# A new load order, own buffers for the last sequence's state stage, and a new instruction order in a fused time-mix and channel-mix kernel

## The edit

It touches five things. In the load queue, the initial state, `wr`, the second input and `wg` move behind the first `turn`. The reduction that makes `pm_s` from the head mask moves from ahead of the first statistics into `f_centre`. `sx` and `xmix` become one tile `mixes`. In the last sequence `vexp`, the second half of the state, `sq` and `yb` lie in `mixes` in place of the tile that holds the channel mix of the sequence before; there ScalarE's value expansion waits for the gate projection and no longer for the previous output, and `b_norm2` on VectorE waits for the previous store. And the order of the steps changes on all engines; VectorE's `second` and `main` lists and GpSimd's `main` list stay as they were.

```diff
@@ -49,24 +49,24 @@
 ORDER = dict(
     tensor=dict(
         first="""
-            f_norm warm4 warm2 warm6 f_lora0 f_lora1 f_m20 warm14 f_dec1 f_m21 f_dec2 f_m22 f_k0 f_k1 f_m23 f_k2
-            f_k3 f_v0 f_m24 f_v1 f_v2 f_v3 f_r0 f_r1 f_r2 f_r3 warm8""".split(),
+            warm8 f_norm warm14 f_lora0 f_lora1 f_m20 warm6 f_m21 f_dec1 f_dec2 warm4 f_k0 f_k1 f_m22 f_k2 f_m23
+            f_k3 f_v0 f_v1 f_m24 f_v2 f_v3 f_r0 f_r1 f_r2 f_r3 warm2""".split(),
         second="""
-            b_g0 b_score0 b_g1 b_g2 f_norm b_score1 b_score2 b_score3 b_score4 b_g3 b_vtok f_lora0 f_lora1
-            b_ktok f_m20 b_kv0 b_kv1 f_dec1 f_m21 f_dec2 b_acc f_k0 f_m22 b_apply0 b_apply1 f_k1 f_k2 f_v0 f_k3
-            b_gn0 b_gn1 f_v1 f_m23 b_wo0 f_m24 b_wo1 f_v2 f_v3 f_r0 b_norm20 b_norm21 f_r1 f_r2 f_r3""".split(),
+            b_score0 b_g0 b_score1 b_score2 b_g1 b_score3 f_norm b_score4 b_g2 b_vtok b_g3 f_lora0 f_lora1
+            b_ktok b_kv0 f_m20 b_kv1 f_m21 f_dec1 f_dec2 f_m22 b_acc b_apply0 f_k0 b_apply1 f_k1 f_k2 f_v0 f_m23
+            f_k3 b_gn0 b_gn1 f_v1 f_m24 b_wo0 b_wo1 f_r0 b_norm20 f_v2 f_v3 b_norm21 f_r1 f_r2 f_r3""".split(),
         main="""
-            c_fk b_score0 c_fr0 b_score1 b_g0 c_fr1 b_score2 c_fv0 c_fv1 b_score3 b_g1 f_norm b_score4 b_g2 b_g3
-            b_vtok f_lora0 f_lora1 b_ktok f_m20 b_kv0 b_kv1 f_m21 f_dec1 f_m22 f_dec2 b_acc f_k0 f_k1 b_apply0
-            b_apply1 f_k2 f_k3 f_v0 f_v1 b_gn0 b_gn1 f_m23 b_wo0 f_m24 b_wo1 f_r0 f_v2 f_v3 f_r1 b_norm20
+            c_fk b_score0 c_fr0 b_score1 c_fr1 b_g0 b_score2 c_fv0 c_fv1 b_score3 b_g1 f_norm b_score4 b_g2 b_g3
+            b_vtok f_lora0 f_lora1 b_ktok f_m20 b_kv0 b_kv1 f_m21 f_dec1 f_dec2 f_m22 b_acc f_k0 b_apply0 f_k1
+            b_apply1 f_k2 f_v0 f_k3 f_v1 b_gn0 b_gn1 f_m23 b_wo0 f_m24 b_wo1 f_v2 f_r0 f_r1 b_norm20 f_v3
             b_norm21 f_r2 f_r3""".split(),
         last="""
-            c_fk b_score0 c_fr0 b_score1 b_g0 b_score2 c_fr1 b_score3 c_fv0 b_score4 c_fv1 b_vtok b_g1 b_g2
-            b_ktok b_kv0 b_kv1 warm14 b_acc b_g3 b_apply0 b_apply1 warm8 warm20 b_gn0 b_gn1 b_wo0 b_wo1 b_norm20
-            b_norm21""".split()),
+            c_fk b_score0 c_fr0 b_score1 c_fr1 b_g0 b_score2 b_g1 b_g2 b_score3 b_g3 b_score4 c_fv0 b_vtok c_fv1
+            b_ktok b_kv0 b_kv1 b_acc warm14 b_apply0 b_apply1 warm8 warm20 b_gn0 b_gn1 b_wo0 b_wo1 warm22
+            b_norm20 b_norm21 warm12""".split()),
     vector=dict(
         first="""
-            f_stats f_norm f_xin f_mix0 f_mix1 f_mix2 f_centre f_mix3 f_mix4""".split(),
+            f_stats f_norm f_xin f_mix0 f_mix1 f_centre f_mix2 f_mix3 f_mix4""".split(),
         second="""
             f_stats b_step1 b_mul0 f_norm f_mix1 b_step2 b_mul1 b_step4 b_red1 b_mul2 f_mix2 b_red2 b_mul3
             b_red3 b_mul4 f_xin b_gate0 b_gate1 b_step8 b_red4 f_mix0 f_mix3 b_kv b_scan b_exp b_var0 b_var1
@@ -76,32 +76,32 @@
             c_out1 b_mul3 b_red3 b_mul4 f_xin b_gate0 b_gate1 b_step8 b_red4 f_mix0 f_mix3 b_kv b_scan b_exp
             b_var0 b_var1 b_root b_nrm0 b_nrm1 b_gn b_wo0 b_xhat20 f_mix4 b_wo1 b_xhat21 b_norm2""".split(),
         last="""
-            b_step1 b_mul0 b_step2 b_mul1 b_red1 b_step4 b_mul2 b_red2 b_mul3 b_red3 b_mul4 c_out0 c_out1
-            b_step8 b_red4 b_kv b_scan b_gate0 b_exp b_var0 b_var1 b_root b_nrm0 b_nrm1 b_gate1 b_gn b_wo0 b_wo1
+            b_step1 b_mul0 b_step2 b_mul1 b_red1 b_step4 b_mul2 b_red2 b_mul3 b_red3 b_mul4 c_out0 b_step8
+            b_red4 c_out1 b_kv b_scan b_exp b_gate0 b_var0 b_var1 b_root b_nrm0 b_nrm1 b_gate1 b_gn b_wo0 b_wo1
             b_xhat20 b_xhat21 b_norm2""".split()),
     gpsimd=dict(
         first="""
-            f_mix1 f_mix2 f_sx f_mix3 f_mix4 f_stats""".split(),
+            f_stats f_mix1 f_sx f_mix2 f_mix3 f_mix4""".split(),
         second="""
-            f_stats b_prod0 b_prod1 b_prod2 b_prod3 b_prod4 b_add1 f_sx b_add2 b_add3 b_add4 b_s0 f_mix1 f_mix2
-            f_mix3 b_wo0 b_wo1 f_mix4""".split(),
+            f_stats b_prod0 b_prod1 b_prod2 b_prod3 b_prod4 b_add1 b_add2 b_s0 f_sx b_add3 b_add4 f_mix1 f_mix2
+            f_mix3 f_mix4 b_wo0 b_wo1""".split(),
         main="""
             b_prod0 f_stats b_prod1 b_prod2 b_prod3 b_prod4 b_add1 b_add2 b_add3 b_s0 f_sx b_add4 f_mix1 f_mix2
             f_mix3 b_wo0 f_mix4 b_wo1""".split(),
         last="""
-            b_prod0 b_prod1 b_prod2 b_prod3 b_prod4 b_add1 b_add2 b_add3 b_add4 b_s0 b_wo0 b_wo1""".split()),
+            b_prod0 b_prod1 b_prod2 b_s0 b_prod3 b_prod4 b_add1 b_add2 b_add3 b_add4 b_wo0 b_wo1""".split()),
     scalar=dict(
         first="""
-            f_mix1 f_norm f_mix2 f_lora0 f_lora1 f_dec1 f_dec2 f_k0 f_k1 f_v0 f_v1 f_mix3 f_r0 f_mix4 f_r1""".split(),
+            f_norm f_mix1 f_mix2 f_lora0 f_lora1 f_dec1 f_dec2 f_k0 f_mix3 f_k1 f_v0 f_v1 f_r0 f_r1 f_mix4""".split(),
         second="""
-            f_norm b_g0 b_rcopy b_g1 b_vtok f_lora0 f_lora1 b_ktok b_kv0 b_kv1 f_mix1 f_dec1 b_decays f_dec2
-            b_exp f_mix2 b_sq0 b_sq1 f_k0 b_gn f_mix3 f_mix4 f_v0 f_k1 f_v1 b_norm2 f_r0 f_r1""".split(),
+            f_norm b_g0 b_g1 b_vtok b_ktok f_lora0 f_lora1 b_kv0 b_kv1 b_decays f_dec1 b_rcopy f_mix1 b_exp
+            f_dec2 f_mix2 b_sq0 b_sq1 f_k0 f_mix3 b_gn f_v0 f_k1 f_mix4 f_v1 b_norm2 f_r0 f_r1""".split(),
         main="""
-            c_fr0 c_fk0 b_rcopy c_fr1 c_fk1 b_g0 f_norm b_g1 b_vtok f_lora0 f_lora1 b_ktok b_kv0 f_mix1 f_dec1
-            b_kv1 b_decays f_dec2 b_exp f_mix2 b_sq0 b_sq1 f_k0 f_v0 b_gn f_mix3 f_mix4 f_k1 f_v1 b_norm2 f_r0
+            c_fr0 c_fk0 b_rcopy c_fr1 c_fk1 f_norm b_g0 b_g1 b_vtok f_lora0 f_lora1 b_ktok b_kv0 b_kv1 f_mix1
+            f_dec1 b_decays f_dec2 b_exp f_mix2 f_k0 b_sq0 b_sq1 b_gn f_mix3 f_k1 f_v0 f_mix4 f_r0 f_v1 b_norm2
             f_r1""".split(),
         last="""
-            c_fr0 c_fk0 b_rcopy c_fr1 c_fk1 b_vtok b_ktok b_decays b_g0 b_kv0 b_kv1 b_exp b_sq0 b_sq1 b_g1 b_gn
+            c_fr0 c_fr1 c_fk0 b_rcopy c_fk1 b_g0 b_vtok b_ktok b_g1 b_kv0 b_kv1 b_decays b_exp b_sq0 b_sq1 b_gn
             b_norm2""".split()),
 )
@@ -145,8 +145,8 @@
         ve1 = sb("ve1", [P, T])
         rs1 = sb("rs1", [P, T])
         xnT = sb("xnT", [P, C, L + 1])
-        sx = sb("sx", [P, C, L])
-        xmix = sb("xmix", [P, 3, C, L])
+        mixes = sb("mixes", [P, 4, C, L])
+        xmix, sx = mixes[:, 0:3, :, :], mixes[:, 3, :, :]
         thA = sb("thA", [T * LORA, P])
         thB = sb("thB", [P, L])
         thR = sb("thR", [P, L])
@@ -199,6 +199,13 @@
         state = (half[:, 0:2 * NC * WS].rearrange("p (c n k) -> p c n k", c=2, n=NC),
                  vexp[:, 0:2, :, :].rearrange("p q t e -> p (q t e)").rearrange("p (c n k) -> p c n k", c=2, n=NC))
+
+
+        free = mixes[:, :, :, :].rearrange("p q c l -> p q (c l)")
+        vexp_end = free.rearrange("p q (t e) -> p q t e", t=T)
+        state_end = mixes[:, 0:2, :, :].rearrange("p q c l -> p (q c l)").rearrange("p (c n k) -> p c n k", c=2, n=NC)
+        sq_end = vexp_end[:, 2]
+        yb_end = mixes[:, 3, :, :]
         kvodd = pp[:, 0, 0:1024].rearrange("p (d c n) -> p d c n", d=S, c=C)
         decays = pp[:, 0, 1024:2048]
@@ -315,9 +322,6 @@
                     sp.dma_start(big[n][:], src).then_inc(w_loaded[n], 16)
             load_big(("wk", wk), ("wv", wv))
-            sp.dma_start(s0_s[:], s0).then_inc(w_loaded["s0"], 16)
-            load_x(1, 1)
-            load_big(("wr", wr), ("wg", wg))
             def store(b):
                 sp.wait_ge(s_["out_ready"], T * b + T)
@@ -342,7 +346,10 @@
                                      ).then_inc(s_["vp_ready"], 16)
             turn(0)
-            load_big(("wo", wo), ("fr", fr), ("fk", fk), ("fv", fv))
+            sp.dma_start(s0_s[:], s0).then_inc(w_loaded["s0"], 16)
+            load_big(("wr", wr))
+            load_x(1, 1)
+            load_big(("wg", wg), ("wo", wo), ("fr", fr), ("fk", fk), ("fv", fv))
             prime(0)
             turn(1)
             reload(2, 0)
...
@@ -869,12 +876,14 @@
                 act.wait_ge(s_["vtokT_ready"], b + 1)
                 act.wait_ge(masks_ready, 4)
-                if not first(b):
+                if last(b):
+                    act.wait_ge(s_["projg_ready"], 2 * b + 2)
+                elif not first(b):
                     act.wait_ge(s_["out_ready"], T * b)
                 for i in range(PER):
-                    if i == PER - 1 and not first(b):
+                    if i == PER - 1 and not first(b) and not last(b):
                         act.wait_ge(s_["stored"], 16 * b)
-                    ins = nc.scalar.activation(vexp[:, i, :, :].rearrange("p t e -> p (t e)"), BA, ACT.Copy,
+                    ins = nc.scalar.activation((vexp_end if last(b) else vexp)[:, i, :, :].rearrange("p t e -> p (t e)"), BA, ACT.Copy,
                                                scale=cm_s[:, i:i + 1])
                 ins.then_inc(s_["vexp_ready"], 1)
...
@@ -1018,11 +1027,6 @@
                 return ins
```

(34 more changed lines are left out.)

## The program it belongs to

```python
xn = _ln(x, ln1_w, ln1_b)
sx = _token_shift(xn, state[:, i1])
xxx = jnp.tanh((xn + sx * maa_x) @ maa_w1).reshape(b, l, 5, 1, EXTRA_MAA)
xxx = jnp.matmul(xxx, maa_w2).reshape(b, l, 5, E)
x5 = xn[:, :, None] + sx[:, :, None] * (maa_stack + xxx)
w = jnp.exp(-jnp.exp(time_decay + jnp.tanh(x5[:, :, 1] @ decay_w1) @ decay_w2))
...
r = (x5[:, :, 3] @ Wr.T).reshape(b, l, H, S)
k = (x5[:, :, 0] @ Wk.T).reshape(b, l, H, S)
v = (x5[:, :, 2] @ Wv.T).reshape(b, l, H, S)
g = jax.nn.silu(x5[:, :, 4] @ Wg.T)
...
def step(s, rkvw):
    r_t, k_t, v_t, w_t = rkvw
    a = k_t[:, :, :, None] * v_t[:, :, None, :]
    out = jnp.einsum('bhk,bhkd->bhd', r_t, u * a + s)
    return (a + w_t[:, :, :, None] * s, out)
...
_, outs = jax.lax.scan(step, s0, xs)
...
att = ((a4 - m) * jax.lax.rsqrt(var + EPS)).reshape(b, l, E) * gn_w + gn_b
x = x + att * g @ Wo.T
xn2 = _ln(x, ln2_w, ln2_b)
sx2 = _token_shift(xn2, state[:, i0])
xk = xn2 + sx2 * ffn_maa_k
xr = xn2 + sx2 * ffn_maa_r
rr = jax.nn.sigmoid(xr @ ffn_Wr.T)
kk = jnp.square(jax.nn.relu(xk @ ffn_Wk.T))
x = x + rr * (kk @ ffn_Wv.T)
```

## The kernel as it stood

| what | before |
|---|---|
| median of 3 runs (lowest to highest) | 829.23 us (826.12 to 829.98) |
| the profiled execution: its time, its span | 831.25 us, 829.4 us |
| granted TensorE clock, mean | 0.95 of full speed |
| busy: PE, DVE, POOL, ACT | 712.0, 507.1, 359.7, 316.8 us (86, 61, 43, 38%) |
| chain that ended last: PE, issue, POOL | 65%, 16%, 8% |
| `thR<-thB` DMA, median from issue to landing, 16 transfers | 2.0 us |
| `wv_s<-wv` DMA, issued at 14.64 us, from issue to landing | 6.9 us |
| `wg_s<-wg` DMA, issued at 16.83 us, from issue to landing | 13.5 us |

### Its profile

How to read it: one execution, slowest core, us unless ns; L and a number is a source line. 1 busy time by engine, 2 the same in 40 slices (tenths; PEclk the granted TensorE clock), 3 DMA queues, 4 the chain that set the end, 5 groups by cost and what they waited for, 6 DMA issues and landing times.

```text
span 829.4 us, 18177 instructions
## 1 busy us (share of the span) xinstructions
PE 712.0 (86%) x7640; PEld 500.1 (60%) x7640; DVE 507.1 (61%) x782; ACT 316.8 (38%) x602; POOL 359.7 (43%) x208
## 2 busy tenths in 40 slices
PE   4695769998799979998699979998699979988677
PEld 4583446846566556847566566747566556836543
DVE  2456844687626974587636973578636973486441
ACT  2112463217433383316533383316532383315211
POOL 1006543573355634573355633673455633671000
PEclk9698769999899999999999999999999998999789
DMA  6800000101000000101001000101000000100000
GB/s 188 350 14 13 8 2 1 51 2 34 3 28 23 27 8 2 53 2 33 2 27 25 27 8 2 53 2 33 2 28 23 27 8 2 26 2 26 2 1 25
DMA packets 17242, 24.75 MB, mean 30 GB/s; under 512 B 5776, under 2 KB 11792, under 8 KB 16144
## 3 DMA queue, kind: packets, MB, share of 16 engines
q1 hardware_dynamic: 17168, 23.61, 9.0%
HBM read 14.16 MB, written 4.19 MB: 22 GB/s over the span
## 4 chain that ended last, share of the span: by engine, by line
PE 65%; issue 16%; POOL 8%; ACT 4%; DVE 4%; DMA 2%; SPq 0%; POOLq 0%; ACTq 0%; DVEq 0%
PE FB L506 24%; PE FA L731 7%; PE FB L514 7%; PE BAB L713 7%; PE FA L752 6%; PE BAB L632 4%; PE BAB L691 3%; POOL xmix L411 3%; PE FA L571 2%; POOL xmix L409 2%; PE BAB L498 2%; ACT xnT L802 1%; DMA thR<-thB 1%; PE FA L765 1%; POOL acc L456 1%
## 5 line engine op out<-in xcount | busy, mean ns | idle before, releaser
L409 POOL TENSOR_TENSOR xmix<-xmix,sx 128x1024 f32<-128x1024 f32 x28 | 67.4, 2405 | 169.8 <-ACT xmix L853 169.8
L440 POOL TENSOR_TENSOR pp<-rT,kT 128x2048 f32<-128x2048 f32 (+1 forms) x32 | 108.6, 3404 | 44.0 <-DVE rT L1097 44.0
L506 PE MATMUL FB<-xmix,wk_s 128*128 128x256 f32 x256 | 69.0, 429 | 9.0 <-POOL xmix L411 9.0
L456 POOL TENSOR_TENSOR acc<-acc,half 128x512 f32<-128x512 f32 x32 | 45.3, 1415 | 57.3 <-DVE half L1178 55.1
L411 POOL TENSOR_TENSOR xmix<-xmix,xnT 128x1024 f32<-128x1024 f32 x28 | 67.6, 2413 | 2.2
L506 PEld LDWEIGHTS FB<-xmix,wk_s 128*128 128x128 f32 x256 | 53.8, 216 | 20.9 <-POOL xmix L411 6.7
L1178 DVE TENSOR_REDUCE half<-half 128x256 f32<-128x2048 f32 (+2 forms) x32 | 64.5, 2016 | 0.6
L506 PE MATMUL FB<-xmix,wg_s 128*128 128x256 f32 x256 | 62.0, 391 | 1.4 <-ACT vexp L966 1.3
L731 PE MATMUL FA<-vexp,fk_s 128*128 128x256 f32 x256 | 58.3, 387 | 2.9 <-DVE vexp L1308 2.7
L713 PE MATMUL BAB<-wo_s,vexp 128*128 128x512 f32 x128 | 58.8, 604 | 2.3 <-DVE vexp L1282 1.9
L506 PEld LDWEIGHTS FB<-xmix,wg_s 128*128 128x128 f32 x256 | 47.2, 192 | 22.1 <-issue 16.0
(11 more groups left out here) (124 smaller groups left out, 1270.9 us busy)
## 6 DMA issues: line engine op xcount, KB each, us to landing
xt<-x SPq DMA_DIRECT2D x8, 512.0 KB, 3.5
vp<-vT SPq DMA_DIRECT2D x128, 32.0 KB, 1.8
out<-vexp SPq DMA_DIRECT2D x8, 512.0 KB, 2.9
wk_s<-wk SPq DMA_DIRECT2D x1, 1024.0 KB, 4.8
wv_s<-wv SPq DMA_DIRECT2D x1, 1024.0 KB, 6.9
wr_s<-wr SPq DMA_DIRECT2D x1, 1024.0 KB, 11.0
wg_s<-wg SPq DMA_DIRECT2D x1, 1024.0 KB, 13.5
thR<-thB SPq DMA_DIRECT2D x16, 64.0 KB, 2.0
```

The costliest lines, as they stand in the source:

```text
L409: nc.gpsimd.tensor_tensor(slot, slot, sx[:], ALU.mult).then_inc(s_["mixm_ready"], 1)
L440: ins = nc.gpsimd.tensor_tensor(pp[:, i % 2, 0:size].rearrange("p (n i j) -> p n i j", i=m, j=m), spread(r.unsqueeze(3), 3, m), spread(k.u ...
L506: ins = nc.tensor.matmul(dst[:, c * L:(c + 1) * L], weight[:, q, c * P:(c + 1) * P], src[:, q, :], start=(q == 0), stop=(q == C - 1))
```

## Expected

The prediction took the start to be bound by the tanh copy's swap, queued behind four weight matrices, the state and the second input. Sum: 829.2 - 8 (start) + 0 (loop) + 1 (last sequence) = 822 us; range 815 to 828.

## Measured

Change in run time: -1.2%.

The changed kernel takes 818.06 us (median of 4 runs, 815.83 to 821.65) against 829.22 us before (826.12 to 829.98): a ratio of 0.9877 with a 95% interval of 0.983 to 0.9923. The profiled execution has a span of 817.5 us at a mean granted TensorE clock of 0.945, against 829.4 us at 0.95.

A forecast was written before the change was run, and what follows sets the result against it.

The forecast's parts named there:

- a start 8 us shorter: First sequence: with only wk and wv ahead of the tanh copy's swap, the start gets about 8 us shorter.
- nothing in the repeated rounds: Loop's six sequences: scan starts when it did, the later GpSimd mix still lies over it; in sum 0.
- 1 us lost at the end: Last sequence: own buffers' gain against added dummy matmuls and a better-clocked feed-forward product, net about +1 us.
- the new landing: First sequence: the swap of the tanh copy's halves, 10.58 us before, was expected to land near 22 us.
- fourteen dummy matmuls ahead of the first LoRA product: Start of the kernel, on TensorE: these dummies may cost up to 1 us.
- the 34 added dummy matmuls: Last sequence: 22 before the second norm's transposes take 6.2 us, transposes about 3 us late; twelve more cost 1 us.
- The better clock of that product: Last sequence: a feed-forward product at a better clock than its 8.65 us gives back up to 1.7 us.
- The own buffers: Last sequence: they free the value expansion from the previous output, about 2 us less.

## Looking back

### Why the prediction was right in the whole, and where its terms were off

The forecast was 822 us, from a start 8 us shorter, nothing in the repeated rounds and 1 us lost at the end. Measured are 818.06 us. Each of the eight sequences has one scan, and between the scans' starts the two profiles differ by -6.6 us (start), -4.0 (second round, not in the sum), +3.4 (repeated rounds) and -4.8 (end). The start was foreseen with its cause; that the second round and the repeated rounds nearly cancel is luck.

The main cause is the load queue in front of the first swap of the tanh copy. With the new queue alone, and nothing else of the change, the kernel took 819.74 us against 828.87: 9.1 of the 11.2 us. The forecast read this from the right row: a copy that takes 2.0 us at the median took 10.58 us behind 4 weight matrices, the state and the second input, and TensorE's gapless work hung on its landing. It put the new landing near 22 us; the swap landed at 23.63 us, TensorE went on at 23.77, and the start, counted to the first scan, became 6.6 us shorter in the changed kernel and 8.9 us with the queue alone. The Trainium skill ("DMA: Bandwidth & Descriptors", section "Queues, rings and completion order") says that on each DMA engine the descriptors of a sequencer's queue are consumed in ring order. The trace agrees: with the queue alone, where nothing but what was issued ahead of the swap changed, its two transfers took 1.9 and 3.3 us from issue to landing, before 9.4 and 10.6; in the changed kernel the longer one took 3.75.

The forecast feared that fourteen dummy matmuls ahead of the first LoRA product would cost up to 1 us. They cost nothing: that product started at 15.89 us, before at 16.23. What the new first lists do cost, against the queue alone, is up to 2 us in the decay products, which ran at the clock's lower level in the profile of the changed kernel (1.93 and 2.08 us; 1.02 and 1.16 us with the queue alone). In the 4.7 us ahead of them TensorE was busy 2.51 us, and the granted clock was then 0.57 for 7.6 us; with the queue alone fourteen dummies stood there, TensorE was busy 4.80 of 4.80 us and the clock stayed at 1.00. That cost does not come in every execution: of six profiles with these first lists three reach the first scan at 101.0 to 101.6 us, with these products at the lower level, and three at 99.0 to 99.6, with the first one at 1.05 us.

The second round was not in the sum at all. It became 4.0 us shorter from its scan to the next one, and with its lists put back this stretch was 98.9 us in place of 96.0. There the scan really is apart from the mixes: it takes 2.29 us, before 3.35.

The repeated rounds were put at 0: the scan was to start when it did, with the GpSimd mix, now later, still over it. Both came about. Counted from the round's first state copy the scan starts 0.7 us earlier, though it now does wait for the decays (1.36 us), which before were ready when VectorE came to it; and the mix lies over 3.28 of its 3.36 us. The step that failed is the one from there to no cost. The scan waits only for what is left of a mix half that is already running (1.21 us, before 1.99), but the second half then waits for the scan, and VectorE's state expansion for the second half: scan and expansion went from 7.88 to 8.80 us. And the decay tanh, 1.5 us later by the same count, makes TensorE wait 2.4 us in each round. The new lists took TensorE's wait before the state's application from 22.2 to 0.8 us in 200 to 660 us, and its whole idle time in the five rounds from 46.2 to 33.1 us, and still these took 471.0 us and not less than 467.6, because TensorE's busy time rose by 16.5 us (421.4 to 437.9 us) at a granted clock of 0.95 in place of 0.99. The loss lies right behind the wait for the tanh: over the 10 us from the scan's start the clock was 0.52 to 0.54 in four of the five rounds, before 0.90 to 1.00. With the old repeated lists in the changed kernel it took 814.12 us, so the pair of new lists costs about 4 us by medians, though the intervals of the two ratios overlap, and about 2 us by the mean of the five rounds in seven profiles. Putting back one ScalarE step alone, the second state copy behind the decay tanh, made it 829.85 us: TensorE's new list depends on that step of ScalarE's, and what the later tanh costs by itself stays open.

The end was put at 1 us longer and became 4.8 us shorter from the seventh scan on (153.8 to 149.0 us). Two steps failed. One was to price the 34 added dummy matmuls at the mean of those already there. Those ran in part at the lower clock, 7.90 us for 56 records; the first 44 added records took 4.91 us and not 6.2, and all 34 delayed the feed-forward product by 1.8 us, not 4, by the chains of waits with and without them. The better clock of that product gave 1.7 us back (8.65 to 6.91 us, as foreseen), so they cost next to nothing. The other, larger one was to give no price to the fourteen dummies that only moved: with them right in front of it, the state's application and the dummies behind it no longer run at 1.2 GHz, and up to the end of the output product this brings the whole 3.8 us. With the dummies alone put back, the kernel took 821.63 us and its last stretch 65.8 us in place of 62.1. The own buffers, credited with 2 us, showed nothing that can be separated. The Trainium skill ("TensorE: Matmul & The Clock Gate", section "Part 1: The HAM clock gate (the "warmup" mystery)") says that activity is what releases the throttle on the array's clock. The trace agrees: the granted clock was 0.50 after a stretch in which TensorE was busy 1.06 of 5.60 us, and 1.00 where it had been busy 5.45 of 5.60 us.

### What to carry to other kernels

A small transfer that an engine waits for belongs ahead of every bulk load that is not needed by then; look in the trace for a copy that takes many times its own median, and list what was issued before it. Idle time of TensorE is not worth its own length: judge a new order by the stretch from one landmark to the same one a round later, with busy time and granted clock beside it, since a wait that goes away can come back as slower products. Steps that contend do not stop when they are shifted; look at which of them starts first, since the later one may wait, and at what the shifted step then lies over. Treat lists of two engines that were made for each other as one change.

### What was unexpected in the hardware

One VectorE scan over 128x1024 takes 2.29 us when no GpSimd tensor_tensor is running at its start. Otherwise it takes what is left of that operation and 2.13 to 2.16 us more, in all 51 such scans of the eight profiles: 1.99 + 2.16 = 4.15 us in the kernel before, 1.21 + 2.15 = 3.36 us in the changed one. The length of the overlap does not decide it: the scan of 3.36 us has GpSimd beside it for 3.28 us, that of 4.15 us for 1.99. It goes both ways: the second half of a GpSimd mix takes 2.17 us alone and 4.04 us when it starts 2.07 us before the scan's end, and the state expansion behind it takes 5.44 us in place of 3.66 alone. So in these rows the two engines do not share but take turns, and the one that starts first goes first. The Trainium skill ("GPSIMD Engine Reference", section "1. Specifications") states that the two engines share SBUF interfaces, with contention for VectorE instructions that have two SBUF inputs, which scan and expansion both are. The trace agrees, and the sizes and the order are from it.
